# A graph attention layer: masks as the stationary operand in bf16, features streamed in three bf16 pieces with the denominator as a 65th column

**Profile.** The page is one execution under the profiler, slowest core; times in us unless marked ns, Lnnn a source line. Parts: engine busy times, 40 slices in busy tenths (PEclk is TensorE's granted clock), DMA queues, the critical chain, the costliest instruction groups (busy, mean ns, idle before and its releaser), DMA issues.

```text
span 1900.1 us, 32717 instructions
## 1 busy us (share of the span) xinstructions
PE 1770.1 (93%) x10286; PEld 1253.2 (66%) x10286; DVE 1608.9 (85%) x2404; ACT 1305.2 (69%) x1733; POOL 460.2 (24%) x414
## 2 busy tenths in 40 slices
PE   6978779999989998999999998999989998999998
PEld 6865336666666666766666666666666666666677
DVE  7869898989888998889888998889888988889831
ACT  4546567777767777777767776777767776777732
POOL 1120112222212222222222222222212122222222
PEclk9976689999999999999999999999999999999999
DMA  5515656565655555565556555565646555465510
GB/s 210 201 36 205 216 192 200 184 206 178 206 173 188 181 192 185 172 204 188 206 171 206 173 185 176 181 206 178 210 163 216 174 194 170 169 205 186 185 46 22
DMA packets 96151, 339.02 MB, mean 178 GB/s; under 512 B 11747, under 2 KB 12067, under 8 KB 93926
## 3 DMA queue, kind: packets, MB, share of 16 engines
q1 hardware_dynamic: 95974, 336.82, 52.8%
HBM read 319.90 MB, written 16.88 MB: 177 GB/s over the span
## 4 chain that ended last, share of the span: by engine, by line
issue 62%; POOL 15%; PE 14%; DVE 5%; ACT 2%; DMA 1%; POOLq 0%; SPq 0%; ACTq 0%; DVEq 0%; PEldq 0%
POOL m_lo L445 9%; POOL arena L435 5%; PE bank L848 3%; PE bank L949 3%; PE bank L965 3%; DVE arena L714 1%; PE bank L895 1%; DVE arena L702 1%; PE bank L834 1%; PE bank L896 1%; PE bank L903 1%; DMA arena<-in_adj_tiles 1%; DMA arena<-in_fc_wt 1%; ACT mneg L523 0%; ACT mpos L522 0%
## 5 line engine op out<-in xcount | busy, mean ns | idle before, releaser
L522 ACT ACTIVATE mpos<-arena 128x1024 fp32r<-128x1024 bf16 x512 | 542.3, 1059 | 297.1 <-PE bank L903 152.9
L714 DVE SCALAR_TENSOR_TENSOR arena<-arena 128x1024 bf16<-128x1024 int32 x512 | 674.1, 1317 | 29.6 <-DVE arena L750 4.5
L702 DVE TENSOR_SCALAR arena<-arena,negd 128x512 bf16<-128x512 f32 x1024 | 532.5, 562 | 105.5 <-ACT mneg L523 90.8
L523 ACT ACTIVATE mneg<-arena 128x1024 fp32r<-128x1024 bf16 x512 | 535.6, 1046 | 0.0
L895 PE MATMUL bank<-mpos,wpos 128*128 128x512 f32 x1024 | 458.6, 448 | 53.4 <-ACT mneg L523 28.7
L445 POOL TENSOR_TENSOR m_lo<-arena,m_hi 128x256 fp32r<-128x256 f32 x256 | 215.0, 844 | 927.0 <-ACT m_hi L532 927.0
L896 PE MATMUL bank<-mneg,wneg 128*128 128x512 f32 x1024 | 415.4, 406 | 0.0
L895 PEld LDWEIGHTS bank<-mpos,wpos 128*128 128x128 f32 x1024 | 199.5, 195 | 144.1 <-ACT mneg L523 39.9
L530 ACT ACTIVATE arena<-bank,fc_bias 128x256 f32<-128x256 f32 x256 | 118.7, 464 | 189.1 <-PE bank L949 165.2
L965 PE MATMUL bank<-fc_hi,m_hi 128*128 128x512 f32 x512 | 229.2, 448 | 11.6 <-POOL m_lo L445 10.1
L896 PEld LDWEIGHTS bank<-mneg,wneg 128*128 128x128 f32 x1024 | 200.7, 196 | 43.7 <-issue 14.4
(11 more groups left out here) (112 smaller groups left out, 1854.9 us busy)
## 6 DMA issues: line engine op xcount, KB each, us to landing
arena<-in_adj_tiles SPq DMA_DIRECT2D x512, 512.0 KB, 3.4
xin<-in_x SPq DMA_DIRECT2D x16, 1024.0 KB, 4.9
arena<-in_x SPq DMA_DIRECT2D x32, 512.0 KB, 4.5
out<-arena SPq DMA_DIRECT2D x32, 512.0 KB, 4.9
arena<-sac_dram SPq DMA_DIRECT2D x49, 256.0 KB, 6.9
arena<-in_fc_wt SPq DMA_DIRECT2D x2, 2048.0 KB, 9.8
fcw<-in_fc_wt SPq DMA_DIRECT2D x2, 128.0 KB, 2.8
arena<-in_fc_b SPq DMA_DIRECT2D x1, 256.0 KB, 4.4
```

Source lines behind the costliest of these rows:

```text
L522: act.activation(mpos[:, q % RM, :], src, ACT.Relu, scale=2.0).then_inc(masks, 1)
L523: act.activation(mneg[:, q % RM, :], src, ACT.Relu, scale=-2.0).then_inc(masks, 1)
L702: ins = dve.tensor_scalar(sign_ring[:, q % RM, u * BLK:(u + 1) * BLK], s_bc[:, par, :], negd[:, j:j + 1], 0.5, ALU.is_ge, ALU.subtract)
L714: dve.scalar_tensor_tensor(out=sign_ring[:, q % RM, :], in0=adj_ring[:, q % RA, :], scalar=0.0, in1=sign_ring[:, q % RM, :], op0=ALU.is_gt ...
```

**Timings so far.**

| | us |
|---|---|
| median of 3 runs | 1906.74 (1904.76 to 1908.91) |
| span of the profiled execution | 1900.1 |
| TensorE matmul busy | 1770.1 (93%) |
| TensorE weight loads busy | 1253.2 (66%) |
| VectorE busy | 1608.9 (85%) |
| ScalarE busy | 1305.2 (69%) |
| GpSimd busy | 460.2 (24%) |

**Task.**

```python
# x (8192, 512) f32, adj (8192, 8192) int32, W (512, 64), F_OUT = 64
h = layernorm(x, ln1_g, ln1_b)
Wh = h @ W                                   # (8192, 64)
f_src, f_dst = Wh @ a[:64, 0], Wh @ a[64:, 0]
e = f_src[:, None] + f_dst[None, :]
e = where(e >= 0, e, 0.2 * e)
att = softmax(where(adj > 0, e, -9e15), axis=1)
x = x + (att @ Wh) @ fc_w.T + fc_b
h2 = layernorm(x, ln2_g, ln2_b)
m = gelu(h2 @ fc1_w.T + fc1_b) @ fc2_w.T + fc2_b      # 512 -> 1024 -> 512
return x + m
```

**Change tried.** The operands of the attention matmuls change places. A 128x128 piece of a mask, now bf16, is loaded as the stationary operand, and the weighted features stream past as 195 bf16 columns: three pieces (each the bf16 rounding of what the pieces before left) of 64 features and one column of ones times the weight, which is the denominator. Each step has 16 matmuls and 16 weight loads of this form; the four denominator matmuls go. The result has rows on partitions, four banks for the four row tiles, the positive part in columns 0 to 194 and the negative part in columns 195 to 389. ScalarE and VectorE scale it by per-partition factors out of SBUF, add the three pieces and divide; four transposes on TensorE bring it back for fc. The f32 sum of features over all tiles moves from ahead of block 0 into its steps. The ring of masks has four buffers instead of two, fc1 has one PSUM bank instead of two, and the MLP's tables are other ones.

```diff
-RM = 2
+RM = 4
+RS = 2
-FC1_AT = (0, 0, 2, 3, 7, 8, 8, 10)
-GELU_AT = (0, 1, 5, 6, 7, 10, 11, 12)
-SPLIT_AT = (2, 4, 5, 5, 8, 12, 12, 12)
-FC2_AT = (1, 4, 6, 7, 10, 11, 13, 14)
+FC1_AT = (0, 1, 3, 4, 6, 7, 9, 10)
+GELU_AT = (1, 2, 4, 6, 7, 9, 10, 12)
+SPLIT_AT = (2, 4, 5, 6, 8, 10, 12, 13)
+FC2_AT = (3, 4, 6, 8, 9, 11, 13, 15)
...
-        mpos = sb("mpos", [P, RM, PAIR * BLK], F32R)
-        mneg = sb("mneg", [P, RM, PAIR * BLK], F32R)
+        mpos = sb("mpos", [P, RM, PAIR * BLK], BF16)
+        mneg = sb("mneg", [P, RM, PAIR * BLK], BF16)
...
+            def copy_piece(p, k):
...
+                    act.copy(wdst[:, tiles, k * FD:(k + 1) * FD], full[c][:, tiles, :]).then_inc(piece_copied, 1)
...
+                    if steps[0][1] and q == EVAC_AT:
+                        act.wait_ge(ac_made, ib)
+                        act.wait_ge(hrow_made, ib)
+                        for t in range(TB):
+                            act.wait_ge(attn_ps, (ib - 1) * TB + (t + 1))
+                            act.activation(att[:, t, :], ps_att[t][:, 0:WC], ACT.Copy,
+                                           scale=ac_blk[:, 1 - par, 0, t:t + 1]).then_inc(att_scaled, 1)
...
+                if q == EVAC_AT:
+                    for t in range(TB):
+                        dve.wait_ge(att_scaled, ib * TB + (t + 1))
+                        dve.scalar_tensor_tensor(out=att[:, t, :], in0=ps_att[t][:, WC:2 * WC],
+                                                 scalar=ac_blk[:, par, 1, t:t + 1], in1=att[:, t, :],
+                                                 op0=ALU.mult, op1=ALU.add).then_inc(attn_ps_free, 1)
...
-                    pe.matmul(ps_pos[:, :], wpos[:, j, :], mpos[:, r, cut], start=(j == 0), stop=(j == NT - 1))
-                    pe.matmul(ps_neg[:, :], wneg[:, j, :], mneg[:, r, cut], start=(j == 0), stop=(j == NT - 1))
-
-                for c, (m, dw) in enumerate(((mpos, den_pos), (mneg, den_neg))):
-                    for u in range(PAIR):
-                        j = PAIR * q + u
-                        o = 32 * (2 * c + u)
-                        half = m[:, r, u * BLK:(u + 1) * BLK].bitcast(BF16)[:, 1::2]
-                        ins = pe.matmul(ps_den[o:o + 3, :], dw[:, j, :], half, start=(q == 0), stop=(q == NQ - 1),
-                                        tile_position=(0, o))
+                    for t in range(TB):
+                        if j == 0:
+                            pe.wait_ge(attn_ps_free, ib * TB + (t + 1))
+                        cut = slice(u * BLK + t * P, u * BLK + (t + 1) * P)
+                        pe.matmul(ps_att[t][:, 0:WC], mpos[:, r, cut], wpos[:, j, :],
+                                  start=(j == 0), stop=(j == NT - 1), skip_group_check=True)
+                        ins = pe.matmul(ps_att[t][:, WC:2 * WC], mneg[:, r, cut], wneg[:, j, :],
+                                        start=False, stop=(j == NT - 1), skip_group_check=True)
...
-            def denominators(ib, q):
-                if q == 1:
-                    pe.wait_ge(den_parts, ib * 2 + 2)
-                    for t in range(TB):
-                        ins = pe.matmul(ps_x[:, t:t + 1], a_bc[:, t * P:(t + 1) * P], ones[:, 0:1],
-                                        start=True, stop=True)
-                    ins.then_inc(den_col, 1)
-                if q == 3:
-                    pe.wait_ge(den_col_read, ib + 1)
-                    pe.matmul(ps_x[:, :], ones[:, :], a_bc, start=True, stop=True).then_inc(den_sum, 1)
+            def transpose_h(ib):
+                pe.wait_ge(hrow_made, ib + 2)
+                for t in range(TB):
+                    ins = pe.transpose(ps_x[:, t * P:(t + 1) * P], hrow[:, t, :], ident[:, :])
+                ins.then_inc(ht_ps, 1)
...
-                pe.wait_ge(gelu_made, n * HT + (h + 1))
+                pe.wait_ge(gelu_made, n * HT + (h + 2))
...
-                        ins = pe.matmul(ps_f[h % 2][:, 0:SUB], wt[:, k, cut], v[:, k, :],
+                        ins = pe.matmul(ps_f, wt[:, k, cut], v[:, k, :],
                                         start=(i == 0), stop=(i == 3 * KT - 1))
```

More of the change, by code:

```diff
@@ L20 @@
 FE = F + 2
+FD = F + 1
+WC = 3 * FD
 HID = 2 * D
@@ L55 @@
 XT_AT = (10, 12)
-HI_AT = (11, 14)
+HI_AT = (12, 14)
 LO_AT = (12, 15)
@@ L63 @@
 WT = NT // 4
-WEIGHTS_AT = (0, 1, 3, 5)
+WEIGHTS_AT = (0, 2, 8, 14)
+PIECE_STEP = 2
+MEAN_AT = 18
+MEAN_TILES = 4
+EVAC_AT = 0
+SUMS_AT = 1
+ROWS_AT = 2
+HT_AT = 3
+HT_COPY_AT = 5
 STAGE1_AT = 10
@@ L102, in gat_layer @@
         xin = early([f"xin{i}" for i in range(RX)], [P, TB, D])
-        wpos = sb("wpos", [P, NT, 2 * F], F32R)
-        wneg = sb("wneg", [P, NT, 2 * F], F32R)
-        full = early(["full_pos", "full_neg"], [P, NT, F])
+        wpos = sb("wpos", [P, NT, WC], BF16)
+        wneg = sb("wneg", [P, NT, WC], BF16)
         fc1_hi = sb("fc1_hi", [P, KT, HID], F32R)
         fc1_lo = sb("fc1_lo", [P, KT, HID], F32R)
+        full = early(["full_pos", "full_neg"], [P, NT, FD])
         fc2_hi = sb("fc2_hi", [P, HT, D], F32R)
         fc2_lo = sb("fc2_lo", [P, HT, D], F32R)
-        mpos = sb("mpos", [P, RM, PAIR * BLK], F32R)
-        mneg = sb("mneg", [P, RM, PAIR * BLK], F32R)
         h2_hi = sb("h2_hi", [P, KT, SUB], F32R)
+        mpos = sb("mpos", [P, RM, PAIR * BLK], BF16)
+        mneg = sb("mneg", [P, RM, PAIR * BLK], BF16)
+        stage = sb("stage", [P, KT * HID], F32)
+        comb = sb("comb", [P, BLK], F32)
+        att = sb("att", [P, TB, WC], F32)
+        num = sb("num", [P, TB, FD], F32)
+        hrow = sb("hrow", [P, TB, P], F32)
+        hmean = sb("hmean", [P, TB, F], F32)
+        mean_bc = sb("mean_bc", [P, F], F32)
+        ac = sb("ac", [P, 2, NT], F32)
+        ac_blk = sb("ac_blk", [P, 2, 2, TB], F32)
+        row3 = sb("row3", [P, D], F32)[0:3, :]
+        tail3 = sb("tail3", [P, D], BF16)[0:3, :]
+        bias3 = sb("bias3", [P, D], BF16)
+        ones3 = sb("ones3", [P, P], BF16)
         h2_lo = sb("h2_lo", [P, KT, SUB], F32R)
@@ L179, in gat_layer @@
         dmax = sb("dmax", [P, 3], F32)
-        warm = sb("warm", [P, 2], F32)
+        warm = sb("warm", [P, 3], F32)
         no_nb = sb("no_nb", [P, TB], F32)
@@ L192, in gat_layer @@
         ps_dt, ps_dmax, _, ps_s = ps_t
-        ps_pos, ps_neg, ps_den, ps_x = banks[0:4]
-        ps_f = banks[4:6]
+        ps_att = banks[0:4]
+        ps_x = banks[4]
+        ps_f = banks[5][:, 0:SUB]
         ps_y = banks[6:8]
@@ L202, in gat_layer @@
         stage2_read = sem("stage2_read")
-        hi_copied = sem("hi_copied")
         full0_made = sem("full0_made")
         full_made = sem("full_made")
+        piece_copied = sem("piece_copied")
+        rest0_made = sem("rest0_made")
+        rest_made = sem("rest_made")
         row3_in = sem("row3_in")
@@ L235, in gat_layer @@
         mean_ps = sem("mean_ps")
-        split_chain = sem("split_chain")
-        low_made = sem("low_made")
-        weights_made = sem("weights_made")
+        negd_made = sem("negd_made")
+        mean_made = sem("mean_made")
         adj_in = [sem(f"adj_in{i}") for i in range(RA)]
@@ L242, in gat_layer @@
         s_free = sem("s_free")
-        ac_in = sem("ac_in")
-        ac_free = sem("ac_free")
+        ac_made = sem("ac_made")
         sign_made = sem("sign_made")
@@ L251, in gat_layer @@
         epi_chain = sem("epi_chain")
-        den_parts = sem("den_parts")
-        den_sum = sem("den_sum")
-        den_read = sem("den_read")
+        att_scaled = sem("att_scaled")
+        hrow_made = sem("hrow_made")
+        ht_ps = sem("ht_ps")
         comb_made = sem("comb_made")
@@ L329, in _ @@
             sp.wait_ge(sact_sb, 1)
-            sp.dma_start(sac_dram[0].rearrange("(t p) -> t p", p=P), sact[:, 0, :]).then_inc(sac_out, 16)
+            sp.dma_start(sac_dram[0].rearrange("(t p) -> t p", p=P), sact[:, :]).then_inc(sac_out, 16)
             sp.wait_ge(sac_out, 16)
             sp.dma_start(s_bc[:, 0, :], sac_dram[0:1, 0:BLK].broadcast_to([P, BLK])).then_inc(s_in[0], 16)
-            sp.wait_ge(sact_sb, 3)
-            for c in range(1, 3):
-                sp.dma_start(sac_dram[c].rearrange("(t p) -> t p", p=P), sact[:, c, :]).then_inc(sac_out, 16)
             def block_sp(ib, par, attn, steps):
@@ L353, in block_sp @@
                     if first and q == ROW3_AT:
-                        sp.wait_ge(sac_out, 48)
                         sp.dma_start(row3, fc2_b.broadcast_to([3, D])).then_inc(row3_in, 16)
                     if first and q == FCB_AT:
-                        sp.wait_ge(stage2_read, 2)
+                        sp.wait_ge(piece_copied, 6 * NT // WT)
+                        sp.wait_ge(mean_ps, 1)
                         sp.dma_start(fcb_bc, fc_b.broadcast_to([P, D])).then_inc(fcb_in, 16)
                     if attn and q == 3 * NQ // 4:
[L360 to L365, removed]
                         sp.wait_ge(s_free, ib + 1)
@@ L400, in _ @@
             pool.memset(ones[:, :], 1.0).then_inc(consts_set, 1)
```

(137 more changed lines are left out.)

100 lines of the change are left out of this document (27 added, 73 removed).

**Effect.** The kernel now needs 8.0% more time.

The changed kernel takes 2061.6 us (median of 4 runs, 2054.4 to 2068.2) against 1905.7 us, a ratio of 1.080 with a 95% interval of 1.076 to 1.084: slower, and above the predicted range of 1850 to 2040. The four runs lie in two pairs, 2054.4 and 2055.5, 2067.8 and 2068.2, and the profile is of the fastest.

What follows compares the result with a forecast made beforehand. The prediction took TensorE's matmul spacing to bound the steady blocks. Its terms, +97 - 16 - 6 - 40 + 5 = +40, gave 1947 us, lowered to 1935 for possibly shorter spacing; range 1850 to 2040.

Steps and rivals of the forecast that it cites:

- "Slower": Sign forecast for the whole kernel's time: slower 0.60, against faster 0.34 and same 0.06.
- The price of the attention (+97 us): Attention of each pair of tiles on TensorE: 1.54 us against 1.35, +0.19 us times 512 pairs.
- The 0.01 us over streaming: Attention matmuls on TensorE: 0.01 us added to 0.081 us for 195 columns, an estimated 0.09 us each.
- The 0.1 us for the types: Attention of each pair on TensorE: about 0.1 us lost going from fp32r to bf16 and back.
- the 16 us forecast for the denominator sums: Behind each block, a 512-column f32 matmul and four short ones go: about 1 us a block, -16 us.
- The forecast's own way to the other side: Attention on TensorE: matmuls at 0.083 us, no step between types, a pair 1.33 us; about 1840 us, faster 0.34.
- The sum for the slow side: Attention on TensorE: if short streams do not hide their loads, 0.11 us apiece, the kernel takes about 2050 us.
- The single fc1 bank (+5 us): In the tail: one bank for fc1 costs some 5 us.
- Four mask buffers: TensorE's waits for masks, 77 us: four buffers instead of two let ScalarE run ahead, 40 us back.
- The price of the start: Ahead of the first block: the 12 us sum over tiles goes, longer weight split takes half back, -6 us.
- That TensorE set the pace before: Steady blocks: TensorE sets the pace, busy 385 of 400 us, so its matmul spacing is the price.

**Why the prediction was wrong.**

The measured slowdown is 156 us (1905.7 to 2061.6), and its main cause is the rearranged MLP, not the swapped operands. In the changed kernel the new step tables cost 119 us (2005.4 against 1886.8 us with two fc1 banks) and the single fc1 bank 56 us (2061.6 against 2005.4). All else in the change, the swap above all, gives back about 20 us: with the MLP as before, the kernel took 1886.8 us against 1907.3, a ratio of 0.989 (0.986 to 0.992). The same arrangement put into the old kernel, with its masks still streaming, made it slower by 213 us.

The cost of the rearranged MLP is waits and, in the smaller part, matmuls that ran longer at a lower granted clock. With two fc1 banks and the old tables TensorE was busy 1469.5 us of the fifteen blocks at a granted clock of 0.98; in the changed kernel it was 1505.8 us at 0.96 for the same matmuls, and 115 us more of idle time. One such place in the changed kernel, where TensorE was busy 5.5 us of ten and the granted clock fell:

```profile
1030.00:1040.00 10.00, 5.54 (x51) 4.47 (x48) 5.46 (x8) 4.00 (x6) 0.00 (x0) 0.92 0.34 115
1040.00:1050.00 10.00, 7.45 (x39) 6.27 (x40) 8.20 (x19) 7.99 (x12) 0.81 (x1) 0.67 0.55 172
1050.00:1060.00 10.00, 10.00 (x79) 8.74 (x78) 8.60 (x12) 7.21 (x10) 2.68 (x3) 0.89 0.78 250
```

(stretch, its length, then busy us of TensorE, its loads, VectorE, ScalarE and GpSimd, the granted clock, DMA share, GB/s).

- **"Slower" was forecast and came, but for another reason.** The forecast of 1935 us rested on a dearer attention; the attention did not get dearer.
- **The price of the attention (+97 us) was mis-sized, and with it the sum.** The forecast was sixteen matmuls 0.09 us apart, 1.44 us, plus 0.1 us for changing between fp32r and bf16, 1.54 us against 1.35. Measured was a spacing of 0.085 us and 1.31 us from the first of them to the next fc2 matmul. The 128x128 bf16 loads are hidden behind 195 columns. The 0.01 us over streaming had been read from fp32r matmuls and was too much for bf16 (0.085 against 195/2.4 ns = 0.081). The 0.1 us for the types was charged to the new kernel alone. Both pay some 0.09 us for going back to fp32r, on the first fc2 matmul (0.32 and 0.33 us to the next start, where the following ones take 0.23), outside the 1.31 and the 1.35 us; the old kernel pays a like step once more inside its 1.35 us, 0.32 us from its last fp32r matmul to the denominators. So the term measured -0.04 us times 512, about -20 us. With the MLP as before TensorE was busy 35 us less over fifteen blocks, which is about this and the 16 us forecast for the denominator sums. The Trainium skill, "TensorE: Matmul & The Clock Gate", section "Back-to-back issue gap", gives N/2.4 + 2.5 ns as the isolated gap on a warm array, 83.75 ns for 195 columns as an estimate from that page, and about 131 ns at 512 columns for a stream of weight loads and matmuls. The trace's stream of loads and matmuls starts one every 85 ns at 195 columns, close to the formula, and its fp32r matmuls of 512 columns one every 233 ns, not 131.
- **The forecast's own way to the other side met its condition and not its time.** A pair in 1.33 us was to give 1840 us; it took 1.31 us, and even with the MLP as before the kernel took 1886.8, and the 47 us between are about the 40 of mask waits and the 6 at the start that did not come. The sum for the slow side was off too: 0.11 us a matmul gives 2060 us without the step between types and 2111 with it, not 2050.
- **The single fc1 bank (+5 us) was charged only where the MLP runs alone.** It cost 56 us; the tail (behind the last block's evacuation) had 8.5 of them, 97.7 us against 89.2, and the blocks 38 in the profiles. In the changed kernel fc1 of the next group waits for the GELU of this one, and ScalarE reaches that GELU only after the masks of its step, so at a boundary TensorE waited 1.25 us for a GELU that itself stood behind late masks.
- **The new tables had no term at all.** This is the step that failed most, 119 us. The forecast priced the engines by their work. The tables fix the order of each engine's instructions, and so how far one may run ahead of another. Moving the copy `h_hi` from step 11 to 12 puts it behind the last GELU, and VectorE, which makes `h_lo` from it in step 12, then waited 55 us in a stretch of 800. Putting this entry back, and fc from step 6 to 5, gave 61 us and took that wait down to 3.5 us; the wait for fc's result only went from 23 to 18 us, and was gone with fc still at step 6 once the other tables were put back. So the copy is the likelier part of the two, which were not tried apart. Putting back the steps of fc1, GELU, split and fc2 gave 54 us and cut TensorE's waits for masks from 22 to 4 us of 800. Which of those four tables does it was not tried.
- **Four mask buffers were to give back 40 of the 77 us that TensorE waited for masks.** The step that fails is the reading of the 77 us: they are waits of the weight loads, which overlap running matmuls. The matmuls themselves waited 33 us in the kernel before, 24 of them in block 0:

```profile
PE bank L895 <- ACT mneg L523: 28.7, 26, 4.1
...
PE bank L895 <- ACT mpos L522: 4.1, 14, 0.4
```

  So there were 9 us to be had in the fifteen blocks. With the swap, four buffers and the MLP as before, the matmuls waited 16 us for masks there and the loads 74 us instead of 45: no gain shows. In the changed kernel the matmuls waited 43 us there and the loads 73, and 55 and 60 in block 0. What four buffers are worth against two was not measured by itself.
- **The price of the start was off by sign.** A gain of 6 us was forecast from moving the sum over tiles; the first evacuation came 11.5 us later. Counted from the exponentials at the head of block 0, it came after 134.5 to 134.9 us in all five profiles with the swapped attention, the MLP old or new, and after 126.6 us before, so 8 us belong to the new block 0. The rest arose ahead of it, where these profiles differ by up to 14 us. Moving the sum did gain: the first masks came 12.9 us after the exponentials instead of 16.8. Block 0 lost more behind that, 12 us, with the matmuls' waits for masks at 55 us instead of 24, one of them 15.8 us long. ScalarE writes 24 pieces of the weights there instead of 8 (1.06 us each); whether they, the f32 sum inside block 0 or its matmuls make the loss was not separated.

That TensorE set the pace before was right, at 385 of 400 us busy. With so little idle time left, new waits of TensorE could hardly hide: of the 130 us that the fifteen blocks became longer, 129 are its idle time (the 35 us of work that the swap saved and the 36 us that the lower clock cost cancel).

What stays open: the run with two banks has row tiles 2 and 3 in one bank, which adds a wait at the boundary, so the 20 us that the swap gives is a lower bound as far as this goes. How much of the loss would go with the clock alone, had it not fallen, no run shows. Two halves of one bank for fc1 were not tried: the Trainium skill, "PSUM — Partial Sum Buffer", section "PSUM bank collisions raise a hardware error", says that two engines may not use the same bank in the same partitions at once, and no run here shows it.

**What to carry to other kernels.**

When a change of data layout also retimes other work that shares the in-order engines, price the two apart: list for every moved operation who waits for it, in which step, and what stands before it in its engine's order. In a software-pipelined kernel one step of slack (the copy in step 11 or 12, used in step 12, moved together with one projection) was worth 61 us here, more than the choice of the stationary operand. Before a wait is counted as time to be won, see whether it is the loads' or the matmuls': here 77 us of the one were 33 of the other. And a buffer given up for an accumulator must be priced in the steady stage: two PSUM banks for fc1 were worth 56 to 72 us.

**What the runs showed of the hardware that was not expected.**

A 195-column bf16 matmul with its own 128x128 bf16 load starts every 0.085 us at a granted clock near full, in each of the groups of sixteen looked at; the load's duration in the profile is 0.100 us, longer than the spacing, and is still hidden. In block 0, from 133 to 135.4, the granted clock is 0.50, that is 1.2 GHz; there they start 0.16 us apart, which is 195/1.2 ns:

```profile
133.33 0.37 PE L903 MATMUL bank<-wpos,mpos 128*128 128x195 bf16 x1
133.49 0.37 PE L905 MATMUL bank<-wneg,mneg 128*128 128x195 bf16 x1
133.65 0.37 PE L903 MATMUL bank<-wpos,mpos 128*128 128x195 bf16 x1
```

The fp32r matmuls of 512 columns start 0.23 us apart beside them (1022.27 and its neighbours: 0.2325 on average, 512/2.4 ns is 0.213), so per column bf16 was the cheaper stream: 0.436 ns against 0.454.
